# Layer normalisation scalars moved to GpSimd, and three transposes moved in TensorE's order, in a gated two-layer block

## Chip, cores and metric

One core of one Trainium2 chip. The metric is the device time of one execution in microseconds; the kernel before takes 338.75 us (median of 3 runs, 338.46 to 338.81).

## The reference, cut to what matters

Eight batches of 128 tokens with 256 channels, all float32, pass through two layers with a residual each time:

```
x = x + tanh(g_xattn[0]) * longconv(ctx, ctx, layernorm(x))        # per head of 8: causal conv of k*v outer products, times q
x = x + tanh(g_ffn[0])   * moe0(layernorm(x))                      # 64 experts, top 6, capacity 128, and a shared one
x = x + tanh(g_xattn[1]) * wkv(layernorm(x), ctx)                  # recurrence over 128 tokens, q turned to channels first
x = x + tanh(g_ffn[1])   * moe1(layernorm(x))                      # 8 experts, top 2, and a shared one

def layernorm(x): return (x - mean(x)) / sqrt(var(x) + 1e-5)
```

Each normalisation needs, for each token, `rs = (var + eps) ** -0.5` and `nb = -mean * rs`; ScalarE then makes `x * rs + nb`.

## The kernel before, in words

Each engine has its own program, in which instructions run in the order in which they are written; semaphores tie them. There is no planner: the order is written out by hand, with tables at the top of the file.

**First half, the long convolution.** Its work is in 32 units `k` (`UNITS`), 16 for each half of the batches. Unit `k` is pair of heads `v = k // 2` and channel tile `t = k % 2`. GpSimd makes the outer products z (`z_of(v)`, two instructions, L393; the first two are VectorE's), TensorE multiplies them with Toeplitz windows `tz` (`conv(k)`, L861 to L891: an even unit has two fp32 products, an odd one four), VectorE multiplies the result with q (`multiplied`, L1136) and sums over 8 columns (`summed`, L1143). `tz` comes in four transfers, in SyncE's queue with all other inputs; `conv(4)` needs the third (heads 4 to 7). `conv(k)` also waits for the product of unit k-4 (`prod_ok`, L880), as its bank is used again.

**q.** `stats_q(i)` on VectorE (L1090) takes mean and variance of a piece of the batches (`bn_stats`, `bn_aggr`), then `veq` = var + eps and `negmq` = -mean (L1101, L1102). GpSimd's `rstd_q` raises `veq` to -0.5 and multiplies; ScalarE's `q_normed` (L703) normalises; TensorE's `q_turn(b)` (L852) turns batch b to channels first, four batches at a time, in front of the units named in `Q_TURN` (L903 to L907); ScalarE's `q_turned` (L689) copies it out of PSUM. VectorE's first product of each half of the batches waits for four such copies.

**ScalarE's order in the first half** (L709 to L724, L806 to L808): normalise and copy q of batches 0 to 3, three small setups, normalise and copy q of batches 4 to 7, then `high0(0)` to `high0(4)`, then `normed(0)`, `turned(0)`, `exp0(0)`. `high0(i)` (L696) splits one eighth of the layer's weights `w0` in two instructions: the high part, and its negative, to which a DMA that GpSimd issues (`low0(i)`, L533) adds the weight, so that the low part is left.

```
            for b in range(HB, B):
                q_turned(b)
            for i in range(5):
                high0(i)
```

**Second half, the expert layers.** Batches go in four pairs `p`, for two layers: 8 stages `m`, in groups `g` (9 a stage in layer 0, 7 in layer 1), counted on by `q`. For each group TensorE runs `up(q)` (L981, 24 matmuls in three passes of high and low parts), ScalarE a Silu, VectorE products (`act_of`), ScalarE and GpSimd the split of the result (`high`, `low`), and TensorE `down(q - 6)` (L1014). Among the groups stand, at places from the tables `FIRST`, `LATER`, `LAYER1`, `WKV0` and others: the normalisation of the next pair (`stats` on VectorE L1159, `rstd` on GpSimd L545, `normed` on ScalarE L726, `pre` on TensorE L913, `turned` on ScalarE L742), its routing (`logits`, `exp0`, `sigmoid`, `best`, `chosen`, `places`, `weights`, `gT`), and the recurrence (`stats2` L1282, `rstd2` L551, `normed2` L734, `kT` L1020, `ek_of`, scans on VectorE, `divided` on GpSimd, `yT` on TensorE L1030, `add_y` on VectorE). `yt`, the recurrence's result that `yT` turns, is kept in the buffer `xn2`, so `normed2(p)` waits for `yT(p-1)` (L737). The last units of the convolution (22 to 31) stand between the first groups (`CONV_AT`), and `stats(1)` on VectorE ahead of `act_of(2)`, ahead of `weights0(0)`, whose result `gT(0)` turns.

TensorE's order around the first normalisation of layer 0 (L903 to L911, L1038 to L1045): units 0 to 17 with both q turns, `o_turn(0)`, `o_turn(1)`, units 18 to 21, `pre(0)`, unit 22, `logits(0)`, `up(0)`. `logits(0)` waits for `xT_hi`, which `turned(0)` makes.

Of the kernel before, what the change touches and what calls it, by code (L numbers as in the profile page):

```python
# [8 lines left out]
ALU = mybir.AluOpType  # L9
# [14 lines left out]
LN_EPS = 1e-5  # L24
ZR, PR = 3, 3
Z_DVE = ((0, 0), (0, 1))
PATCHED = 1
Q_TURN = (1, 10)
WARM = 30
SPARE = 412  # L30

# [2 lines left out]
Q_PIECES = ((0, 2), (2, 4), (4, 8))  # L34


TB = 2
# [11 lines left out]
QS = [n * NG0 if n <= NPAIR else NPAIR * NG0 + (n - NPAIR) * NG1 for n in range(STEPS + 1)]  # L49
# [145 lines left out]
def build(nc, small_d, x, ctx_t, ctx_rev, conv_pad, w0, w1, taps_d, gate_d, out):  # L195
    es = ExitStack()
    with es:
# [305 lines left out]
        def _(pool):  # L503
# [33 lines left out]

            def rstd_q(p):
                at = slice(TB * p, TB * (p + 1))
                pool.wait_ge(qvar_ok, 2 * (min(p, len(Q_PIECES) - 1) + 1))  # L540
                pool.tensor_tensor(rsq[:, at], veq[:, at], nhalf[:, at], ALU.pow).then_inc(qrstd_ok, 1)
                pool.wait_ge(qrstd_ok, p + 1)
                pool.tensor_tensor(nbq[:, at], negmq[:, at], rsq[:, at], ALU.mult).then_inc(qscale, 1)

            def rstd(n):  # L545
                pool.wait_ge(var_ok, 2 * (n + 1))
                pool.tensor_tensor(rs[:], ve[:], nhalf[:, 0:TB], ALU.pow).then_inc(rs_ok, 1)
                pool.wait_ge(rs_ok, n + 1)
                pool.tensor_tensor(nb[:], negm[:], rs[:], ALU.mult).then_inc(rstd_ok, 1)

            def rstd2(p):  # L551
                pool.wait_ge(var2_ok, 2 * (p + 1))
                pool.tensor_tensor(rs2[:], ve2[:], nhalf[:, 0:TB], ALU.pow).then_inc(rs2_ok, 1)
                pool.wait_ge(rs2_ok, p + 1)
                pool.tensor_tensor(nb2[:], negm2[:], rs2[:], ALU.mult).then_inc(rstd2_ok, 1)
# [288 lines left out]
        def _(pe):  # L844
# [48 lines left out]
            def o_turn(p):  # L893
                s = p // 2
                pe.wait_ge(oc_ok, HALF * (s + 1))
                if s == 0:
                    pe.wait_ge(qT_ok, B)
                for i in range(TB):
                    for t in range(NT):
                        mm = turn(M[p][:, i * C + t * P:i * C + (t + 1) * P], oc[s][:, t, TB * p + i - HB * s, :])  # L900
                mm.then_inc(oT_ps, 1)
# [139 lines left out]
            for q in range(QN + LAG):  # L1041
                m, g = place(min(q, QN - 1))
                if q < QN:
                    p, at, rec = m - 2, routing(m), recurrence(m)
                    up(q)  # L1045
                    if q == 2:
                        places(0)
                    if q == 3:
                        gT(0)
                    if 0 <= p < NPAIR and g == rec["kT"]:  # L1050
                        kT(p)
                    if m < STEPS - 1:
                        if g == at["norm"]:
                            pre(m + 1)
                        if g == at["logits"]:
                            logits(m + 1)
                        if m + 1 < NPAIR and g == at["places"]:
                            places(m + 1)
                        if g == at["gT"]:
                            gT(m + 1)  # L1060
                for k in CONV_AT.get(q, ()):
                    conv(k)
                if q == TURNED_AT:
                    o_turn(2)
                    o_turn(3)
                if q == TURNED_AT + 1:
                    down(TURNED_AT - LAG)
                if q >= LAG and q != TURNED_AT:
                    down(q - LAG)
                if (m, g) in Y_BEHIND:  # L1070
                    yT(Y_BEHIND[m, g])
                if q < QN and 0 <= p < 2 and g == QS[m + 1] - QS[m] - 1:
                    yT(p)


        @block.vector
        def _(dve):
# [12 lines left out]
            def stats_q(i):  # L1090
                first, end = Q_PIECES[i]
                dve.wait_ge(x_in[i], 16)
                for b in range(first, end):
                    dve.bn_stats(bstq[:, b, :], xs[:, b, :]).then_inc(qstep, 1)  # L1094
                dve.wait_ge(qstep, first + end)
                dve.sem_inc(passed_dve, 1)
                for b in range(first, end):
                    dve.bn_aggr(mvq[:, b, :], bstq[:, b, :]).then_inc(qstep, 1)
                dve.wait_ge(qstep, 2 * end)
                dve.sem_inc(passed_dve, 1)  # L1100
                dve.tensor_scalar(veq[:, first:end], mvq[:, first:end, 1], LN_EPS, None, ALU.add).then_inc(qvar_ok, 1)  # L1101
                dve.tensor_scalar(negmq[:, first:end], mvq[:, first:end, 0], -1.0, None, ALU.mult).then_inc(qvar_ok, 1)  # L1102

            def patch(hp):
                dve.wait_ge(d_in, 16)
# [53 lines left out]
            def stats(n):  # L1159
                if n < NPAIR:  # L1160
                    dve.wait_ge(x1_ok, n + 1 if n < 2 else NPAIR)
                else:
                    dve.wait_ge(x3_ok, n - NPAIR + 1)
                dve.sem_inc(passed_dve, 1)
                for i in range(TB):
                    dve.bn_stats(bst[:, i, :], xs[:, TB * (n % NPAIR) + i, :]).then_inc(ln_step, 1)  # L1166
                dve.wait_ge(ln_step, 4 * n + 2)
                dve.sem_inc(passed_dve, 1)
                for i in range(TB):
                    dve.bn_aggr(mv[:, i, :], bst[:, i, :]).then_inc(ln_step, 1)  # L1170
                dve.wait_ge(ln_step, 4 * n + 4)
                dve.sem_inc(passed_dve, 1)
                if n > 0:
                    dve.wait_ge(xn_ok, TB * n)
                dve.tensor_scalar(ve[:], mv[:, :, 1], LN_EPS, None, ALU.add).then_inc(var_ok, 1)
                dve.tensor_scalar(negm[:], mv[:, :, 0], -1.0, None, ALU.mult).then_inc(var_ok, 1)

            def add_conv(p):
                dve.wait_ge(oT_ps, p + 1)
# [102 lines left out]
            def stats2(p):  # L1282
                dve.wait_ge(x2_ok, p + 1)
                dve.sem_inc(passed_dve, 1)
                for i in range(TB):
                    dve.bn_stats(bst2[:, i, :], xs[:, TB * p + i, :]).then_inc(ln2_step, 1)
                dve.wait_ge(ln2_step, 4 * p + 2)
                dve.sem_inc(passed_dve, 1)
                for i in range(TB):
                    dve.bn_aggr(mv2[:, i, :], bst2[:, i, :]).then_inc(ln2_step, 1)  # L1290
                dve.wait_ge(ln2_step, 4 * p + 4)
                dve.sem_inc(passed_dve, 1)
                if p > 0:
                    dve.wait_ge(xn2_ok, TB * p)
                dve.tensor_scalar(ve2[:], mv2[:, :, 1], LN_EPS, None, ALU.add).then_inc(var2_ok, 1)
                dve.tensor_scalar(negm2[:], mv2[:, :, 0], -1.0, None, ALU.mult).then_inc(var2_ok, 1)

            def scan(dst, src):
                dve.tensor_tensor_scan(dst[:].rearrange("p t b r -> p (t b r)"),
# [186 lines left out]
```

## Time and profile before

| | us |
|---|---|
| median of 3 runs (lowest, highest) | 338.75 (338.46, 338.81) |
| profiled execution | 338.44 |
| its span | 336.7 |
| busy: TensorE | 328.7 (98%) |
| busy: VectorE | 218.2 (65%) |
| busy: GpSimd | 206.8 (61%) |
| busy: ScalarE | 179.0 (53%) |

PE is TensorE's matmuls, PEld its weight loads, DVE VectorE, ACT ScalarE, POOL GpSimd, SP SyncE. L12 is line 12 of the kernel. In a timeline a row is one instruction or several like ones merged (x4): its start, its time, the engine, the line, what it writes <- what it reads with shapes; in brackets how long the engine was idle ahead of it and for whom. Instructions overlap a little at their ends, so the next can start before the one in front is over. Helpers record under one line: L846 are all transposes, whatever their purpose, and a name such as `oc` or `xn` can be another tensor in the same memory (q normalised lies in `oc`, the recurrence's `yt` in `xn`). PEclk is the clock that TensorE was granted: 1.00 is 2.4 GHz, 0.50 is 1.2 GHz. The times are of one profiled execution.

### The profile page before, as it was taken

The page shows a single profiled execution, that of the slowest core. Times are in us where ns is not written, and L with a number is a line of the kernel's source. Part 1 is how long each engine was busy: PE and PEld are TensorE (multiplying, and loading weights), DVE is VectorE, ACT ScalarE, POOL GpSimd, SP SyncE. Part 2 cuts the span into 40 slices and gives each one's busy share as a digit, 9 for nine tenths or more (in the row PEclk, how much of TensorE's full clock was granted, in tenths as well). Part 3 has the DMA queues.
Part 4 walks back from the last instruction along what each step waited for, and adds up shares of the span by engine and source line. Part 5 has one row for each costly group of instructions (what it writes and reads, how often), then busy time and mean ns, then how long its engine had stood idle before and what let it go on. Part 6 is the DMA issues. An engine that isn't in the chain of part 4 may idle for free.

```text
span 336.7 us, 7032 instructions
## 1 busy us (share of the span) xinstructions
PE 328.7 (98%) x2626; PEld 320.4 (95%) x2626; DVE 218.2 (65%) x436; ACT 179.0 (53%) x284; POOL 206.8 (61%) x220
## 2 busy tenths in 40 slices
PE   6999899999999999999999999999999999999996
PEld 5888799999999999999999999999999999999996
DVE  4999999573644576967597673878398743522353
ACT  2359887352474368623866449563965226522232
POOL 4999689265883558737485757988694435333310
PEclk9999999999999999999999999999999999999999
DMA  5999999757542113220356741222120303042100
GB/s 148 331 412 389 234 216 212 153 133 238 154 136 65 33 29 106 61 66 0 98 156 189 228 134 40 62 64 53 28 78 20 96 16 95 31 81 54 41 33 31
DMA packets 27553, 39.95 MB, mean 119 GB/s; under 512 B 4288, under 2 KB 23424, under 8 KB 27520
## 3 DMA queue, kind: packets, MB, share of 16 engines
q1 hardware_dynamic: 26336, 32.93, 31.9%
q0 software_dynamic: 1152, 6.55, 9.6%
q8 instruction: 21, 0.34, 0.4%
q14 instruction: 12, 0.10, 0.1%
q10 hardware_dynamic: 32, 0.02, 0.0%
HBM read 38.12 MB, written 1.37 MB: 117 GB/s over the span
## 4 chain that ended last, share of the span: by engine, by line
PE 83%; DVE 10%; issue 4%; DMA 1%; DVEq 0%; ACT 0%; SPq 0%; ACTq 0%
PE U L981 48%; PE DN L1014 27%; DVE oc L1143 4%; PE M L846 3%; DVE prod L1136 2%; PE M L934 2%; DMA xs<-in_x 1%; DVE bstq L1094 1%; PE DN L889 1%; PE DN L890 1%; PE U L887 1%; PE U L890 1%; PE U L889 1%; PE DN L887 1%; DVE bst L1166 0%
## 5 line engine op out<-in xcount | busy, mean ns | idle before, releaser
L981 PE MATMUL U<-xT_hi,w_hi 128*128 128x256 f32 x488 | 127.2, 283 | 0.0
L981 PE MATMUL U<-xT_hi,w_lo 128*128 128x256 f32 x488 | 125.2, 280 | 0.0
L577 POOL TENSOR_TENSOR hT_lo<-av,hT_hi 128x512 fp32r<-128x512 f32 x55 | 75.7, 1376 | 55.8 <-ACT hT_hi L791 55.7
L981 PE MATMUL U<-xT_lo,w_hi 128*128 128x256 f32 x488 | 96.7, 280 | 0.0
L981 PEld LDWEIGHTS U<-xT_hi,w_hi 128*128 128x128 f32 x488 | 92.0, 189 | 0.6
L981 PEld LDWEIGHTS U<-xT_hi,w_lo 128*128 128x128 f32 x488 | 92.1, 189 | 0.2
L981 PEld LDWEIGHTS U<-xT_lo,w_hi 128*128 128x128 f32 x488 | 74.3, 188 | 0.0
L791 ACT ACTIVATE hT_hi<-av 128x512 fp32r<-128x512 f32 x60 | 37.9, 632 | 60.1 <-PE DN L1014 59.9
L1251 DVE TENSOR_TENSOR sil<-G,U 128x512 f32<-128x512 f32 x44 | 30.1, 684 | 56.0 <-PE U L981 48.9
L1014 PE MATMUL DN<-w_hi,hT_hi 128*128 128x256 f32 (+1 forms) x248 | 63.8, 290 | 0.1
L1014 PE MATMUL DN<-w_lo,hT_hi 128*128 128x256 f32 (+1 forms) x248 | 61.5, 281 | 0.0
L1014 PEld LDWEIGHTS DN<-w_hi,hT_hi 128*128 128x128 f32 (+1 forms) x248 | 46.8, 189 | 0.9 <-issue 0.6
L1014 PEld LDWEIGHTS DN<-w_lo,hT_hi 128*128 128x128 f32 (+1 forms) x248 | 46.7, 188 | 0.0
L1014 PE MATMUL DN<-w_hi,hT_lo 128*128 128x256 f32 (+1 forms) x248 | 39.7, 280 | 0.0
L772 ACT ACTIVATE U<-U 128x512 f32<-128x512 f32 x44 | 25.6, 581 | 21.7 <-PE U L981 21.6
L598 POOL TENSOR_TENSOR w_lo<-w_raw,w_hi 128x512 fp32r<-128x512 f32 x21 | 29.1, 1384 | 12.8 <-ACT w_hi L804 12.6
L1254 DVE TENSOR_TENSOR av<-sil,U 128x512 f32<-128x512 f32 x44 | 30.3, 688 | 6.4 <-ACT U L772 2.1
L1014 PEld LDWEIGHTS DN<-w_hi,hT_lo 128*128 128x128 f32 (+1 forms) x248 | 33.9, 189 | 0.0
L393 POOL TENSOR_TENSOR z<-cr 128x512 f32<-128x512 f32 x30 | 32.3, 1152 | 1.5 <-PE U L890 0.9
L1262 DVE TENSOR_TENSOR av<-sil,U 128x512 f32<-128x512 f32 x16 | 10.9, 683 | 23.4 <-PE U L981 18.4
L1143 DVE TENSOR_REDUCE oc<-prod 128x64 f32<-128x512 f32 x32 | 21.4, 674 | 0.0
L779 ACT ACTIVATE sil<-U 128x512 f32<-128x512 f32 x16 | 9.5, 594 | 14.8 <-PE U L981 14.8
(147 smaller groups left out, 481.0 us busy)
## 6 DMA issues: line engine op xcount, KB each, us to landing
G<-gate_rows SPq DMA_DIRECT2D x136, 64.0 KB, 2.1
w_raw<-in_w SPq DMA_DIRECT2D x8, 800.0 KB, 15.1
w_lo<-in_w POOLq DMA_DIRECT2D x8, 800.0 KB, 9.9
w_raw<-in_w SPq DMA_DIRECT2D x10, 512.0 KB, 4.3
G<-gate_rows SPq DMA_DIRECT2D x16, 128.0 KB, 3.1
tz<-taps_with_d SPq DMA_DIRECT2D x1, 1024.0 KB, 9.8
ct<-in_ctx_t SPq DMA_DIRECT2D x4, 256.0 KB, 4.9
out_x<-xs SPq DMA_DIRECT2D x8, 128.0 KB, 1.8
```

Of the source, the lines that this page charges most:

```text
L393: engine.tensor_tensor(z[:, t, v % ZR].rearrange("p (g j i) -> p g j i", j=HD, i=HD), rows.unsqueeze(3).to_broadcast(whole), rows.unsqueez ...
L577: pool.tensor_tensor(hT_lo[:, q % 2], av[:, q % AVR], hT_hi[:, q % 2].bitcast(F32), ALU.subtract).then_inc(hT_lo_ok, 1)
L598: pool.tensor_tensor(lo, raw, hi.bitcast(F32), ALU.subtract).then_inc(s1_lo, 1)
L772: act.activation(gate, gate, ACT.Silu).then_inc(sil_ok, 1)
L791: act.activation(hT_hi[:, q % 2].rearrange("p j k -> p (j k)"), av[:, q % AVR].rearrange("p j k -> p (j k)"), ACT.Copy).then_inc(hT_hi_ok, 1)
L846: return pe.transpose(dst, src, ident[:])
L981: mm = pe.matmul(dst, w[:, col + t * step:col + t * step + P], xp[:, n % 2, t, :], start=(i == 0), stop=(i == len(parts) - 1))
L1014: mm = pe.matmul(DN[:, i, 0:C], h[0:rows, q % 2, j, i * P:(i + 1) * P], w[0:rows, at:at + C], start=(g == 0 and k == 0 and (j, w) == parts ...
L1143: dve.tensor_reduce(oc[s][:, t, :, hp * 2 * HD:(hp + 1) * 2 * HD], prod[:, k % PR].rearrange("p (b r i) -> p b r i", b=HB, i=HD), AX.X, AL ...
L1251: dve.tensor_tensor(t, G[:, i % GR].rearrange("p j k -> p (j k)"), value, ALU.mult).then_inc(t_ok, 1)
L1254: dve.tensor_tensor(to, t, gate, ALU.mult).then_inc(av_ok, 1)
L1262: dve.tensor_tensor(to, t, value, ALU.mult).then_inc(av_ok, 1)
```

## The change

Four edits. The two small VectorE instructions behind each normalisation's `bn_aggr` go to GpSimd, in front of its power of -0.5, for q and for both kinds of normalisation behind; GpSimd now waits for the aggregates, and VectorE's aggregates wait, from the second pair on, for GpSimd's scale of the pair in front. The first four batches of q are turned in front of unit 2 (was 1), the last four in front of unit 13 (was 10). `yT(p)` of the pairs 0 and 1 stands ahead of the group's `down` (was behind it).

```diff
--- before.py
+++ after.py
@@ -25,7 +25,7 @@
 ZR, PR = 3, 3
 Z_DVE = ((0, 0), (0, 1))
 PATCHED = 1
-Q_TURN = (1, 10)
+Q_TURN = (2, 13)
 WARM = 30
 SPARE = 412
 
@@ -537,18 +537,31 @@
 
             def rstd_q(p):
                 at = slice(TB * p, TB * (p + 1))
-                pool.wait_ge(qvar_ok, 2 * (min(p, len(Q_PIECES) - 1) + 1))
+                pool.wait_ge(qstep, 2 * Q_PIECES[min(p, len(Q_PIECES) - 1)][1])
+                pool.tensor_scalar(veq[:, at], mvq[:, at, 1], LN_EPS, None, ALU.add).then_inc(qvar_ok, 1)
+                pool.tensor_scalar(negmq[:, at], mvq[:, at, 0], -1.0, None, ALU.mult).then_inc(qvar_ok, 1)
+                pool.wait_ge(qvar_ok, 2 * (p + 1))
                 pool.tensor_tensor(rsq[:, at], veq[:, at], nhalf[:, at], ALU.pow).then_inc(qrstd_ok, 1)
                 pool.wait_ge(qrstd_ok, p + 1)
                 pool.tensor_tensor(nbq[:, at], negmq[:, at], rsq[:, at], ALU.mult).then_inc(qscale, 1)
 
             def rstd(n):
+                pool.wait_ge(ln_step, 4 * (n + 1))
+                pool.tensor_scalar(ve[:], mv[:, :, 1], LN_EPS, None, ALU.add).then_inc(var_ok, 1)
+                if n > 0:
+                    pool.wait_ge(xn_ok, TB * n)
+                pool.tensor_scalar(negm[:], mv[:, :, 0], -1.0, None, ALU.mult).then_inc(var_ok, 1)
                 pool.wait_ge(var_ok, 2 * (n + 1))
                 pool.tensor_tensor(rs[:], ve[:], nhalf[:, 0:TB], ALU.pow).then_inc(rs_ok, 1)
                 pool.wait_ge(rs_ok, n + 1)
                 pool.tensor_tensor(nb[:], negm[:], rs[:], ALU.mult).then_inc(rstd_ok, 1)
 
             def rstd2(p):
+                pool.wait_ge(ln2_step, 4 * (p + 1))
+                pool.tensor_scalar(ve2[:], mv2[:, :, 1], LN_EPS, None, ALU.add).then_inc(var2_ok, 1)
+                if p > 0:
+                    pool.wait_ge(xn2_ok, TB * p)
+                pool.tensor_scalar(negm2[:], mv2[:, :, 0], -1.0, None, ALU.mult).then_inc(var2_ok, 1)
                 pool.wait_ge(var2_ok, 2 * (p + 1))
                 pool.tensor_tensor(rs2[:], ve2[:], nhalf[:, 0:TB], ALU.pow).then_inc(rs2_ok, 1)
                 pool.wait_ge(rs2_ok, p + 1)
@@ -1063,14 +1076,14 @@
                 if q == TURNED_AT:
                     o_turn(2)
                     o_turn(3)
+                if q < QN and 0 <= p < 2 and g == QS[m + 1] - QS[m] - 1:
+                    yT(p)
                 if q == TURNED_AT + 1:
                     down(TURNED_AT - LAG)
                 if q >= LAG and q != TURNED_AT:
                     down(q - LAG)
                 if (m, g) in Y_BEHIND:
                     yT(Y_BEHIND[m, g])
-                if q < QN and 0 <= p < 2 and g == QS[m + 1] - QS[m] - 1:
-                    yT(p)
 
 
         @block.vector
@@ -1096,10 +1109,6 @@
                 dve.sem_inc(passed_dve, 1)
                 for b in range(first, end):
                     dve.bn_aggr(mvq[:, b, :], bstq[:, b, :]).then_inc(qstep, 1)
-                dve.wait_ge(qstep, 2 * end)
-                dve.sem_inc(passed_dve, 1)
-                dve.tensor_scalar(veq[:, first:end], mvq[:, first:end, 1], LN_EPS, None, ALU.add).then_inc(qvar_ok, 1)
-                dve.tensor_scalar(negmq[:, first:end], mvq[:, first:end, 0], -1.0, None, ALU.mult).then_inc(qvar_ok, 1)
 
             def patch(hp):
                 dve.wait_ge(d_in, 16)
@@ -1165,15 +1174,11 @@
                 for i in range(TB):
                     dve.bn_stats(bst[:, i, :], xs[:, TB * (n % NPAIR) + i, :]).then_inc(ln_step, 1)
                 dve.wait_ge(ln_step, 4 * n + 2)
+                if n > 0:
+                    dve.wait_ge(rstd_ok, n)
                 dve.sem_inc(passed_dve, 1)
                 for i in range(TB):
                     dve.bn_aggr(mv[:, i, :], bst[:, i, :]).then_inc(ln_step, 1)
-                dve.wait_ge(ln_step, 4 * n + 4)
-                dve.sem_inc(passed_dve, 1)
-                if n > 0:
-                    dve.wait_ge(xn_ok, TB * n)
-                dve.tensor_scalar(ve[:], mv[:, :, 1], LN_EPS, None, ALU.add).then_inc(var_ok, 1)
-                dve.tensor_scalar(negm[:], mv[:, :, 0], -1.0, None, ALU.mult).then_inc(var_ok, 1)
 
             def add_conv(p):
                 dve.wait_ge(oT_ps, p + 1)
@@ -1285,15 +1290,11 @@
                 for i in range(TB):
                     dve.bn_stats(bst2[:, i, :], xs[:, TB * p + i, :]).then_inc(ln2_step, 1)
                 dve.wait_ge(ln2_step, 4 * p + 2)
+                if p > 0:
+                    dve.wait_ge(rstd2_ok, p)
                 dve.sem_inc(passed_dve, 1)
                 for i in range(TB):
                     dve.bn_aggr(mv2[:, i, :], bst2[:, i, :]).then_inc(ln2_step, 1)
-                dve.wait_ge(ln2_step, 4 * p + 4)
-                dve.sem_inc(passed_dve, 1)
-                if p > 0:
-                    dve.wait_ge(xn2_ok, TB * p)
-                dve.tensor_scalar(ve2[:], mv2[:, :, 1], LN_EPS, None, ALU.add).then_inc(var2_ok, 1)
-                dve.tensor_scalar(negm2[:], mv2[:, :, 0], -1.0, None, ALU.mult).then_inc(var2_ok, 1)
 
             def scan(dst, src):
                 dve.tensor_tensor_scan(dst[:].rearrange("p t b r -> p (t b r)"),
```

## Rows read from the trace of the kernel before

**Rows 1.** Waits of the whole run, TensorE alone: in total, times, longest us

```profile
PE M L846 <- POOL anti L515: 2.4, 1, 2.4
```

**Rows 2.** Stretches: us; busy PE, PEld, DVE, ACT, POOL; PEclk; DMA share, GB/s

```profile
60.00:333.60 273.60, 272.95 (x2308) 270.70 (x2306) 165.88 (x317) 139.89 (x235) 159.35 (x153) 1.00 0.30 84
333.60:336.70 3.10, 0.20 (x2) 0.00 (x0) 0.88 (x2) 0.00 (x0) 0.00 (x0) 1.00 0.24 85
```

**Rows 3.** Timeline of VectorE, last piece of q: start, us, instruction

```profile
17.43 0.38 DVE L1098 BATCH_NORM_AGGREGATE mvq<-bstq 128x2 f32<-128x6 f32 x4
17.96 0.62 DVE L1101 TENSOR_SCALAR veq<-mvq 128x4 f32<-128x4 f32 x1
...
18.56 0.68 DVE L1136 TENSOR_TENSOR prod<-U,qt 128x512 f32<-128x512 f32 x1
```

**Rows 4.** Timelines of VectorE and TensorE, stats(1) and gT(0)

```profile
54.20 1.70 DVE L1175 TENSOR_SCALAR ve<-mv 128x2 f32<-128x2 f32 x1
...
58.00 0.41 PE L846 MATMUL M<-ident,g_tok 128*64 128x128 f32 x2 [0.24 <-DVE g_tok L1232]
```

**Rows 5.** Timeline of GpSimd, units of z and the first nb

```profile
21.34 4.03 POOL L393 TENSOR_TENSOR z<-cr 128x512 f32<-128x512 f32 x4
...
38.52 0.19 POOL L549 TENSOR_TENSOR nb<-negm,rs 128x2 f32<-128x2 f32 x1
```

**Rows 6.** Timeline of TensorE and VectorE, first q turn

```profile
9.29 0.60 PE L846 MATMUL M<-ident,oc 128*128 128x128 f32 x4
...
11.03 0.69 DVE L1136 TENSOR_TENSOR prod<-U,qt 128x512 f32<-128x512 f32 x1 [0.29 <-ACT qt L693]
```

**Rows 7.** Timeline of TensorE, units 4 to 13

```profile
14.50 0.73 PEld L887 LDWEIGHTS U<-z,tz 128*128 128x128 f32 x4 [0.25 <-DMA tz<-taps_with_d]
...
22.38 0.60 PE L846 MATMUL M<-ident,oc 128*128 128x128 f32 x4
...
23.25 1.03 PE L887 MATMUL U<-z,tz 128*128 128x256 f32 x4
...
26.71 0.59 PE L889 MATMUL U<-z,tz 128*128 128x256 f32 x2
```

**Rows 8.** Timeline of ScalarE, from the second q turn to xT_hi

```profile
22.80 0.66 ACT L693 ACTIVATE qt<-M 128x256 f32<-128x256 f32 x2 [0.22 <-PE M L846]
...
23.87 1.56 ACT L699 ACTIVATE w_hi<-w_raw 128x1600 fp32r<-128x1600 f32 x1
...
37.44 1.54 ACT L701 ACTIVATE w_lo<-w_hi 128x1600 fp32r<-128x1600 f32 x1
38.88 1.08 ACT L731 ACTIVATE xn<-xs,nb,rs 128x256 f32<-128x256 f32 x2
...
41.20 0.59 ACT L745 ACTIVATE xT_hi<-M 128x512 fp32r<-128x512 f32 x1
```

**Rows 9.** Timeline of TensorE, from unit 21 to the logits

```profile
39.25 0.59 PE L890 MATMUL DN<-z,tz 128*128 128x256 f32 x2
40.02 0.66 PE L846 MATMUL M<-ident,xn 128*128 128x128 f32 x4 [0.17 <-ACT xn L731]
41.42 1.10 PE L887 MATMUL DN<-z,tz 128*128 128x256 f32 x4 [0.75 <-DVE prod L1136]
42.36 1.00 PE L934 MATMUL M<-small,xT 128*128 128x64 f32 x8
```

**Rows 10.** Timelines of TensorE and ScalarE, yT(0) and kT(1)

```profile
158.82 0.36 PE L1014 MATMUL DN<-w_hi,hT_hi 128*128 128x256 f32 x1
...
160.31 0.60 PE L846 MATMUL M<-ident,xn 128*128 128x128 f32 x4
162.15 0.66 PE L846 MATMUL M<-ident,xn 128*128 128x128 f32 x4 [0.54 <-ACT xn L739]
...
161.01 1.09 ACT L739 ACTIVATE xn<-xs,nb,rs 128x256 f32<-128x256 f32 x2 [1.53 <-PE M L846]
```

**Rows 11.** Timeline of TensorE, warm-up transposes

```profile
2.37 5.06 PE L846 MATMUL M<-ident 128*128 128x128 f32 x30 [2.37 <-POOL anti L515]
```

## The prediction

> **What bounds the kernel now.** I read the waits by engine first, TensorE's alone. It waits six times in 336.7 us: 2.4 us for GpSimd's constants at the start [rows 1], once for VectorE's first z, and four times, 0.2 to 0.75 us each, which stand in brackets in the timelines below. The table of stretches says the same: from 60.0 to 333.6 us TensorE is busy 272.95 of 273.60 us [rows 2]. So behind 60 us only two things can change the time: one of TensorE's few gaps there, or a later arrival at 60 us. Ahead of 60 us the chain of waits runs over VectorE (in each of the 16 units of the first half a product and a reduction) and reaches TensorE again at about 41 to 58 us. The question is when TensorE reaches the first `pre`, the logits and the first group of layer 0. For this I read the timelines of TensorE, ScalarE and VectorE side by side, 8 to 60 us.
>
> **Epsilon and sign on GpSimd.** Thirty small VectorE instructions go (2 in each of 3 pieces of q, 8 `stats`, 4 `stats2`), thirty-two come on GpSimd. On VectorE such a pair is cheap or dear with what GpSimd does: behind the last piece's four `bn_aggr` (done at 17.81) `veq` takes 0.62 us and the next product starts only at 18.56 [rows 3]; in `stats(1)` `ve` alone takes 1.70 us [rows 4]. On GpSimd an operation on two elements costs 0.19 us [rows 5]; I take 0.3 us for a pair with its wait, between 0.16 (they overlap fully) and 0.6 us (two operations and a self wait of 0.1 each). In the chain of one normalisation this replaces a pair of about the same length, so the exchange is nought there, plus or minus 0.3. By the Trainium skill (GPSIMD Engine Reference, Key points) VectorE is structurally about twice as fast for elementwise work, which speaks against the move; the rows with 0.62 and 1.70 us on VectorE disagree, as the pair there costs more than on GpSimd, and in the sum TensorE hides either figure.
>
> What VectorE gains: 0.6 to 0.7 us at `stats_q(2)`, about 0.25 at `stats(0)`, 1.7 at `stats(1)`. The last is what TensorE waits for at `gT(0)`: 0.24 us [rows 4]. More than this gap can't be won there, as TensorE is busy up to it. Term: -0.24. The new waits on `rstd_ok` and `rstd2_ok` ahead of `bn_aggr` ask for the normalisation one pair earlier, finished a stage ago; queued behind them are the aggregates and the next `act_of`; cost nought. GpSimd's waits on `ln_step` take the place of those on `var_ok` and come sooner.
>
> **First q turn, unit 1 to unit 2.** Now it starts at 9.29 and VectorE's first product follows at 11.03, 1.74 later [rows 6]. VectorE loses two pairs in `stats_q(0)` and `(1)`, so z and `conv(0)` start up to 0.6 us sooner, but `conv(1)` (1.73 us, as below) now stands ahead of the turn: turn at about 10.4, first product at 12.1 instead of 11.03. VectorE then runs its seven steps without a gap and reaches `stats_q(2)` at about 16.3 (15.9 before), which its own saving of 0.7 turns into -0.3 by the fifth product. TensorE doesn't gain: `conv(4)` waits for the Toeplitz rows of heads 4 to 7, whose transfer releases it at 14.50 [rows 7], in the same place of SyncE's queue as before. Cost on the path: nought, with a small bank of -0.3 on VectorE.
>
> **Second q turn, unit 10 to unit 13.** This is the step that I think decides. TensorE now reaches it at 22.38, and with eight transposes at 0.109 us it takes 0.87 us, up to 23.25 [rows 7]. From 14.50 on TensorE has no gap worth naming, and `conv(4)` is held by a transfer, so units 4 to 9 end at 22.38 in the new order too; the units 10, 11 and 12 stand ahead of the turn and last from 23.25 to 26.71, 3.46 us [rows 7] (an even unit 0.87, an odd one 1.73). New start of the turn: 22.38 + 3.46 = 25.84. Its banks and products are no matter; its reader is. ScalarE's program is in order: four copies of q from 22.80, then five pairs of copies for `w0` (`high0(0)` to `high0(4)`), then `normed(0)`. The first piece starts at 23.87, right behind the last copy of q; the last one starts its second half at 37.44 and is done at 38.98; `normed(0)` starts at 38.88 without a gap [rows 8]. So ScalarE is full from 22.80 to 39.96, and each microsecond by which the turn is late arrives at `normed(0)`: 38.88 + 3.46 = 42.34. GpSimd's `nb` is done at 38.71 now [rows 5], so the two arrive together today, and what VectorE and GpSimd gain or lose here is covered by 3 us.
>
> TensorE's `pre(0)` goes from 40.02 to 43.48. Ahead of it TensorE ends `conv(21)` at 39.84, so it idles for 3.6 us. Part is given back: today `conv(22)` waits 0.75 us for VectorE's product 20 and starts at 41.42; then that product is long done and the unit follows `pre(0)` at once, 43.92 to 44.79. The logits need ScalarE's `xT_hi`, done at 41.79 today and at 45.25 then; they start at 45.31 where they start at 42.36 now [rows 8, 9]. Term: +2.95. Everything between the logits and 60 us shifts with it; VectorE's chain (sigmoid, best, chosen) shifts by about 2.5 and has 1.7 less to do in it, so it doesn't fall behind. Also moved: `low0(0)` to `low0(2)`, whose accumulating DMAs wait for ScalarE's second halves, and with them, in GpSimd's queue, z of the units 18 to 21. With the pieces ready at about 30.4, 33.4 and 36.4 and 1.0 us for a z [rows 5], those z are done at about 32.3, 33.3, 35.3 and 36.3; the units start at 34.5, 35.4, 37.1 and 38.0, so 1.7 us are left. None of TensorE's six waits is for the low weights' landing. Bounds of the term: below 2.4 (the turn comes half a microsecond sooner), above 3.5 (nothing given back).
>
> **yT ahead of down.** TensorE turns the result of pair 0 at 160.31, behind a `down` from 158.82. ScalarE's `normed2(1)` waits for it (its buffer is the one that is turned) and starts at 161.01, after 1.53 us idle; TensorE then waits 0.54 us for it at 162.15 [rows 10]. With the turn 1.4 us earlier the stall goes; GpSimd's scale for that pair is then the later input of `normed2(1)`, by about 0.2, with 1 us to spare. Its own input (`divided`, a unit earlier) is ready. The other `yT` has no gap behind it. Term: -0.54, between nought and that, as there is no other wait of TensorE after 60 us.
>
> **Sum**, against the profiled execution (span 336.7, its own time 338.44): +2.95 - 0.24 - 0.54 = +2.17, so 340.6. The median of the runs is 338.75, 0.3 above that execution; on this scale the forecast is 340.9. Everything else is covered by TensorE at 99.8%.
>
> **Rivals.** (a) *TensorE's clock falls in the new gap.* The granted clock is 1.00 (2.4 GHz) in every stretch, also in the last, where TensorE is idle for 2.9 of 3.1 us [rows 2]; the new gap of 3.6 us is longer than any in the trace. What the low level costs is seen at the start: 30 transposes in 5.06 us [rows 11], where 30 at 0.109 take 3.3; 1.8 us lost. With this behind 43.5 us the time is 342.7, and 344.3 if the low stretch lasts twice as long. For it: length of the gap, and a further 0.5 us gap ahead of the logits. Against: a gap of nearly this length shows no fall. Chance 0.22. The Trainium skill (TensorE: Matmul & The Clock Gate, Why this matters for your kernels) warns of idle gaps between bursts of matmuls, behind which the array runs at half its clock; the idle end of this trace shows no such fall.
> (b) *The other side: ScalarE's late copies don't reach TensorE.* That takes that the turn is reached by about 22.4 after all, or that `high0` isn't what holds `normed(0)`. Then VectorE's savings count: about 0.5 at product 20 and `pre(0)`, 0.24 at `gT(0)`, 0.54 at `kT(1)`: 338.75 - 1.3 = 337.5. It decides at ScalarE's first copy of q: if later than 23.5, this is out. For it: VectorE's and GpSimd's chain ends at the same moment as ScalarE's, 38.7 against 38.9. Against: ScalarE's copies show no gap in which 3.46 us could go. Chance 0.10.
> (c) *It comes to nothing*: half of the delay is taken up by ScalarE, and the gains of (b) pay the rest; within 0.7 us of before. I see no place for it. Chance 0.06.
> (d) *GpSimd becomes late*: the added pairs hold `hT_lo` or z behind them. 32 instructions at 0.15 to 0.2 us on an engine with slack before nearly each of its waits; at worst a few tenths at the first groups, inside the range of the main case.
>
> **How the numbers follow.** Main case 0.62 at 340.9, own range 340.2 to 341.7. From 339.4 to 343.2 holds it with the nearer half of (a) and the upper edge of (c), about 8 in 10. A measurement here can tell 0.2%, 0.7 us. Slower by more: main case and (a), 0.84, and some of (c): 0.85. Same 0.04, faster 0.11.
>
> **What would show it.** ScalarE's copies of q at about 26.3 instead of 22.8; `high0(0)` at about 27.3; `normed(0)` at about 42.3; TensorE idle between 39.8 and 43.5 with ScalarE's `xn` as releaser; logits at about 45.3; no wait at `gT(0)` and none at `kT(1)`; `conv(4)` still at about 14.5 behind a transfer. Wrong, if `normed(0)` starts ahead of 40 us, or if TensorE's granted clock is below 1.00 behind the gap, in which case (a) holds.

## The result, and the profile after

The changed kernel takes 341.85 us (median of 6 executions, 340.56 to 343.39) against 338.71 (6 executions) of the kernel before, 1.0103 times as long, with a 95% interval of 1.008 to 1.0125: slower by 3.5 us. The profiled execution takes 341.89, its span is 340.2.

**Waits of TensorE, whole run of the changed kernel** (in total, times, longest us; to set beside [rows 1]):

```profile
PE M L859 <- ACT xn L744: 3.6, 1, 3.6
PE M L859 <- POOL anti L515: 2.4, 1, 2.4
PE U L900 <- DMA tz<-taps_with_d: 0.6, 1, 0.6
PE DN L1027 <- DVE xs L1271: 0.4, 1, 0.4
PE U L900 <- DVE z L393: 0.3, 1, 0.3
```

Lines have moved: L846 is L859, L1014 is L1027. The first row, 0.17 us before [rows 9], is nearly as long as the whole loss: a transpose waits 3.6 us for ScalarE's `xn`. The smaller parts, worked out below, nearly cancel. The waits of 0.24 for `g_tok` [rows 4] and of 0.54 for the recurrence's `xn` [rows 10] are gone.

**Timeline of ScalarE, changed kernel**, answering to [rows 8]:

```profile
26.25 0.66 ACT L706 ACTIVATE qt<-M 128x256 f32<-128x256 f32 x2 [2.22 <-PE M L859]
...
27.33 1.56 ACT L712 ACTIVATE w_hi<-w_raw 128x1600 fp32r<-128x1600 f32 x1
...
40.90 1.54 ACT L714 ACTIVATE w_lo<-w_hi 128x1600 fp32r<-128x1600 f32 x1
42.35 1.08 ACT L744 ACTIVATE xn<-xs,nb,rs 128x256 f32<-128x256 f32 x2
...
45.12 0.59 ACT L758 ACTIVATE xT_hi<-M 128x512 fp32r<-128x512 f32 x1
```

ScalarE idles 2.22 us until TensorE has turned q, and from there every row of [rows 8] up to `normed(0)` comes 3.45 to 3.47 us later: 22.80 to 26.25, 23.87 to 27.33, 38.88 to 42.35. Nothing in between gives way. `xT_hi` is 3.92 us late, as TensorE's transposes in front of it are slow.

**Timeline of TensorE, changed kernel**, answering to [rows 7] and [rows 9]:

```profile
14.51 1.13 PE L900 MATMUL U<-z,tz 128*128 128x256 f32 x4 [0.58 <-DMA tz<-taps_with_d]
...
25.84 0.60 PE L859 MATMUL M<-ident,oc 128*128 128x128 f32 x4
...
39.24 0.59 PE L903 MATMUL DN<-z,tz 128*128 128x256 f32 x2
43.48 1.12 PE L859 MATMUL M<-ident,xn 128*128 128x128 f32 x4 [3.64 <-ACT xn L744]
44.39 1.91 PE L900 MATMUL DN<-z,tz 128*128 128x256 f32 x4
46.09 1.13 PE L947 MATMUL M<-small,xT 128*128 128x64 f32 x8
```

Unit 4 is still held by its transfer until 14.5. The four transposes behind the gap take 1.12 us where they took 0.66, and unit 22 takes 1.91 instead of 1.10.

**Stretches of the changed kernel** (columns as in [rows 2]) say why:

```profile
39.80:43.40 3.60, 0.04 (x1) 0.00 (x0) 2.65 (x5) 3.57 (x4) 2.46 (x3) 0.93 1.03 208
43.40:46.50 3.10, 3.02 (x12) 2.62 (x12) 0.16 (x1) 1.11 (x3) 0.69 (x1) 0.53 1.05 209
46.50:50.00 3.50, 3.50 (x24) 3.24 (x24) 3.06 (x7) 2.71 (x4) 3.50 (x5) 1.00 0.84 169
```

The granted clock, third column from the right, is 0.53 in the stretch behind the idle one and 1.00 again behind 46.5: 1.2 GHz for about 3 us.

The shift of TensorE's landmarks, worked out from the two timelines, is a good way to see where such a difference is made:

| landmark | before | after | shift |
|---|---|---|---|
| `pre(0)` | 40.02 | 43.48 | 3.46 |
| `logits(0)` | 42.36 | 46.09 | 3.73 |
| `gT(0)` | 58.00 | 61.47 | 3.47 |
| last `o_turn` | 74.89 | 78.23 | 3.34 |
| `pre(2)` | 94.75 | 98.66 | 3.91 |
| `gT(2)` ahead of `yT(0)` | 158.68 | 162.68 | 4.00 |
| `kT(1)` | 162.15 | 165.45 | 3.30 |
| logits of stage 5 | 215.90 | 219.09 | 3.19 |
| last `gT` | 293.57 | 297.03 | 3.46 |

One step of it isn't in the forecast at all, the 0.6 us between 75 and 95. **Timelines of GpSimd and TensorE there, changed kernel:**

```profile
92.09 1.29 POOL L581 TENSOR_TENSOR av<-av,G 128x512 f32<-128x512 f32 x1 [1.63 <-DMA G<-gate_rows]
...
93.99 1.29 POOL L590 TENSOR_TENSOR hT_lo<-av,hT_hi 128x512 fp32r<-128x512 f32 x1
...
95.33 0.75 PE L1027 MATMUL DN<-w_hi,hT_lo 128*128 128x256 f32 x4
```

GpSimd waits for a group's gate rows, so its `hT_lo` is done at 95.28, and TensorE's `down`, whose matmul in front started at 94.92, goes on with the low parts only at 95.33. Matmuls of `down` otherwise start 0.12 us apart, so about 0.3 us are lost here; the other 0.3 us arise between the last `o_turn` (78.23) and the next `gT` (87.50), and no single wait in the trace accounts for them.

The row of 0.4 in the table of waits is a later wait of `down`, for VectorE's `add` of stage 4. It can be followed back to the recurrence of the last pair. **Timelines of ScalarE before, then of ScalarE, VectorE and TensorE in the changed kernel, stage 4:**

```profile
236.16 1.09 ACT L739 ACTIVATE xn<-xs,nb,rs 128x256 f32<-128x256 f32 x2 [2.76 <-PE M L846]
```

```profile
239.57 1.09 ACT L752 ACTIVATE xn<-xs,nb,rs 128x256 f32<-128x256 f32 x2 [3.05 <-POOL nb L568]
...
248.04 0.69 DVE L1259 TENSOR_TENSOR av<-sil,U 128x512 f32<-128x512 f32 x1 [0.40 <-ACT U L785]
...
265.56 0.36 PE L1027 MATMUL DN<-w_hi,hT_hi 128*128 128x256 f32 x1 [0.40 <-DVE xs L1271]
```

Before, `normed2(3)` waits for TensorE and starts 0.69 us behind its transposes (235.47). Now it waits for GpSimd's `nb`, behind the added pair, and starts 0.98 us behind them (238.59). ScalarE has no gap from there to its activation at 247.43; VectorE waits 0.40 us for that one, and its `add` starts at 264.67, 3.44 us later than before where TensorE is 3.15 later.

**Timelines of TensorE and ScalarE, changed kernel**, answering to [rows 10]:

```profile
162.90 0.60 PE L859 MATMUL M<-ident,xn 128*128 128x128 f32 x4
...
165.45 0.60 PE L859 MATMUL M<-ident,xn 128*128 128x128 f32 x4
...
163.84 1.09 ACT L752 ACTIVATE xn<-xs,nb,rs 128x256 f32<-128x256 f32 x2 [0.37 <-POOL nb L568]
```

`yT(0)` stands ahead of `down`, `kT(1)` waits for nobody. ScalarE's releaser is now GpSimd's `nb`.

### The profile page after: what moved, and what is told of

It reads as the page before. It is cut to its first block, busy times and chain, and to the rows that moved or that the text cites. A ratio compares the mean times of both kernels' runs of the same rounds, so it can differ in the third digit from the quotient of the medians.

```text
span 340.2 us, 7019 instructions
## 1 busy us (share of the span) xinstructions
PE 329.7 (97%) x2626; PEld 321.4 (94%) x2626; DVE 207.1 (61%) x406; ACT 179.7 (53%) x284; POOL 214.9 (63%) x252
## 4 chain that ended last, share of the span: by engine, by line
PE 74%; ACT 8%; DVE 5%; issue 4%; POOL 4%; DMA 4%; SPq 0%; DVEq 0%; POOLq 0%; ACTq 0%
PE U L994 41%; PE DN L1027 22%; PE M L859 2%; ACT w_lo L714 2%; DMA tz<-taps_with_d 2%; ACT w_hi L712 2%; PE M L947 2%; PE DN L900 2%; PE U L900 1%; POOL av L581 1%; POOL hT_lo L590 1%; PE DN L902 1%; PE DN L903 1%; PE U L903 1%; PE U L902 1%
## 5 line engine op out<-in xcount | busy, mean ns | idle before, releaser
L1027 PE MATMUL DN<-w_hi,hT_hi 128*128 128x256 f32 (+1 forms) x248 | 64.0, 290 | 0.5 <-DVE xs L1271 0.4
L1027 PE MATMUL DN<-w_lo,hT_hi 128*128 128x256 f32 (+1 forms) x248 | 61.5, 281 | 0.0
L1027 PEld LDWEIGHTS DN<-w_hi,hT_hi 128*128 128x128 f32 (+1 forms) x248 | 46.8, 189 | 1.4 <-issue 1.1
L1027 PEld LDWEIGHTS DN<-w_lo,hT_hi 128*128 128x128 f32 (+1 forms) x248 | 46.7, 188 | 0.0
L1027 PE MATMUL DN<-w_hi,hT_lo 128*128 128x256 f32 (+1 forms) x248 | 39.8, 281 | 0.1
L1027 PEld LDWEIGHTS DN<-w_hi,hT_lo 128*128 128x128 f32 (+1 forms) x248 | 33.9, 189 | 0.3 <-POOL hT_lo L590 0.3
L572 POOL TENSOR_TENSOR xT_lo<-xT,xT_hi 128x512 fp32r<-128x512 f32 x8 | 11.2, 1398 | 12.2 <-ACT xT_hi L758 12.2
```

The costliest lines, as they stand in the source:

```text
L572: pool.tensor_tensor(xT_lo[:, n % 2], xT[:], xT_hi[:, n % 2].bitcast(F32), ALU.subtract)\
L1027: mm = pe.matmul(DN[:, i, 0:C], h[0:rows, q % 2, j, i * P:(i + 1) * P], w[0:rows, at:at + C], start=(g == 0 and k == 0 and (j, w) == parts ...
```

## The experiments

Times are medians; each is set against the kernel before on the same chip, whose median lies between 338.61 and 338.97 us. Timelines, waits and stretches are of one profiled execution each. The labels e1 to e11 are used in the text behind.

**The second q turn alone (e1)** (kernel before):

```diff
-Q_TURN = (1, 10)
+Q_TURN = (1, 13)
```

> The kernel before with the second q turn alone in front of unit 13. My theory (ScalarE's queue carries the late turn on): copies of q from 26.3 us, normed(0) at 42.3, logits at 45.3 or, where the granted clock falls in the gap, about 46; no gain of 0.24 at gT(0) and none of 0.54 at kT(1); 338.7 + 2.95 = 341.7 without a fall of the clock, about 342.5 with one. Rival (the loss comes from the moves to GpSimd): 338.7, unchanged.

Measured: 342.06 (341.94 to 342.16, 4 executions), before 338.61, ratio 1.0104 (1.0091 to 1.0117). **Waits of TensorE and stretches, second turn alone:**

```profile
PE M L846 <- ACT xn L731: 3.6, 1, 3.6
...
PE M L846 <- ACT xn L739: 0.5, 1, 0.5
PE M L934 <- ACT xT_hi L745: 0.3, 1, 0.3
```

```profile
39.80:43.40 3.60, 0.28 (x2) 0.00 (x0) 3.49 (x6) 3.57 (x4) 2.02 (x3) 1.00 1.05 214
43.40:46.50 3.10, 2.48 (x17) 2.03 (x17) 1.23 (x2) 1.34 (x3) 0.92 (x1) 1.00 1.04 213
```

One number in a table makes the whole loss. Logits come at 45.55, +3.19 (0.23 of it is the transfer of unit 4, later in this execution). In this profiled execution the clock is at 1.00 behind the same gap of 3.6 us, and TensorE instead waits 0.3 us for `xT_hi` (forecast 0.5 for that case). The three other executions have a granted mean of 0.994 or 0.995, like those of the changed kernel, so the clock fell in them too, though where isn't recorded; they are only 0.05 to 0.22 us longer than this one. One thing that was expected of this run missed: TensorE's wait at `gT(0)` is gone here too, although VectorE keeps its pairs.

**The gap filled (e2)** (changed kernel):

```diff
+            pe.wait_ge(x1_ok, 1)
+            for i in range(30):
+                turn(TURN[:, i % 4 * P:(i % 4 + 1) * P], ident[:])
             pre(0)
```

> The changed kernel with 30 transposes of the identity (3.3 us of work at 0.109 us each) in TensorE's gap ahead of pre(0). If the fall of the granted clock in the gap costs what the timelines say (logits at 46.09 against 45.31 as forecast), the clock stays 1.00, logits come at about 45.3 and the time is about 340.6, with the spread between executions gone. Rival (the clock costs nothing, other waits make the 341.85): 341.8 as before.

Measured: 341.02 (340.3 to 341.29, 5 executions), ratio 1.0071 (1.0059 to 1.0083). **Stretches, gap filled:**

```profile
39.80:43.40 3.60, 3.56 (x32) 3.24 (x30) 3.09 (x6) 3.57 (x4) 2.67 (x3) 1.00 1.02 204
43.40:46.50 3.10, 2.47 (x17) 2.02 (x17) 1.22 (x2) 1.35 (x3) 0.91 (x1) 1.00 1.02 203
```

TensorE is busy with transposes that nobody reads, and the clock stays at 1.00, with a granted mean of 0.999 or 1.00 in all five executions. The medians, 341.85 and 341.02, differ by 0.8 us, the ratios, 1.0103 and 1.0071, by 1.1 us, with intervals that just overlap; the time lies between the theory's 340.6 and the rival's 341.8. The timelines show the same: from `pre(0)` to the logits TensorE takes 2.61 us in the changed kernel and 1.83 here (43.72 to 45.55), 1.84 in e1; the intervals alone don't prove it. What is left over the kernel before, 2.4 us, is the late ScalarE less what the other edits give.

**The second turn back at unit 10 (e3)** (changed kernel):

```diff
-Q_TURN = (2, 13)
+Q_TURN = (2, 10)
```

> The changed kernel with the second q turn in front of unit 10 again. Theory: GpSimd's longer rstd_q has q normalised at 24.0 instead of 22.6 us, so TensorE stalls about 1.2 us in the turn; high0(0) starts at about 25.0, normed(0) at about 40.1, logits at about 43.0; 338.7 + 0.65 - 0.24 - 0.54 = 338.6, no fall of the clock. Rival (the GpSimd part is itself what costs): 341 or more.

Measured: 338.56 (337.98 to 339.72, 12 executions), before 338.61, ratio 1.0003 (0.9995 to 1.0012). **Timelines of TensorE and ScalarE, turn at unit 10:**

```profile
23.41 0.93 PE L859 MATMUL DN<-ident,oc 128*128 128x128 f32 x4 [0.35 <-ACT oc L719]
...
24.81 1.55 ACT L712 ACTIVATE w_hi<-w_raw 128x1600 fp32r<-128x1600 f32 x1
...
39.83 1.08 ACT L744 ACTIVATE xn<-xs,nb,rs 128x256 f32<-128x256 f32 x2
```

The turn does stall, as q comes late from GpSimd, but for 0.35 us and not the 1.2 expected, and the whole rest of the change then breaks even. So about 3.4 of the 3.5 us (1.0103 less 1.0003) are the place of this one turn; later by three units it doesn't stall, and costs more.

**yT alone (e4)** (kernel before; the two lines of `yT(p)` stand ahead of `down`):

> The kernel before with yT ahead of down alone. Theory: TensorE's wait of 0.54 us at kT(1) is gone, all else unchanged: 338.2. Rival (the gap is filled by something else, or down is late for it): 338.7.

Measured: 337.81 (337.22 to 339.12, 11 executions), ratio 0.9981 (0.9968 to 0.9994): faster than both. **Timeline of ScalarE, yT alone:**

```profile
159.63 1.09 ACT L739 ACTIVATE xn<-xs,nb,rs 128x256 f32<-128x256 f32 x2
161.06 0.63 ACT L791 ACTIVATE hT_hi<-av 128x512 fp32r<-128x512 f32 x1 [0.33 <-PE DN L1014]
```

`normed2(1)` starts 1.4 us sooner than in [rows 10], and no wait for it is left in TensorE's list. Nor is the wait at `gT(0)`, which this edit doesn't touch: it comes and goes with small differences ahead of it (unit 4 starts 0.49 us later in this execution).

**Epsilon and sign alone (e5)** (changed kernel with `Q_TURN = (1, 10)` and `yT` behind `down`):

> Epsilon and sign on GpSimd alone, both q turns and yT as before. Theory: ScalarE has q normalised about 1 us later for batches 2 and 3 (10.4 against 9.4) and 1.4 us later for 6 and 7 (24.0 against 22.6), so TensorE stalls in both q turns; the first stall pushes unit 3 past the transfer of 14.5 by about 0.6 us, the second costs about 1.3; against it -0.5 in VectorE's chain and -0.24 at gT(0): 339 to 339.8. Rival (VectorE's time is all that counts): 337.9.

Measured: 339.95 (339.76 to 340.2, 5 executions), before 338.65, ratio 1.0038 (1.0026 to 1.005): slower, and just above the range expected. **Timeline of TensorE, epsilon and sign alone:**

```profile
23.11 0.60 PE L859 MATMUL M<-ident,oc 128*128 128x128 f32 x4
24.32 0.93 PE L859 MATMUL DN<-ident,oc 128*128 128x128 f32 x4 [0.60 <-ACT oc L719]
```

The first turn delays unit 4 and all behind it (the second turn comes at 23.11 instead of 22.38), and the second turn waits again. GpSimd's four small pairs for q lie on the path at these places.

**The first turn alone (e6)** (kernel before with `Q_TURN = (2, 10)`):

> The kernel before with the first q turn alone in front of unit 2. Theory: without VectorE's saved pairs z is not sooner, the first product comes at about 12.8 (11.03 before, 12.03 in the changed kernel), stats_q(2) about 1 us later, and VectorE's chain carries that 1 us to pre(0): 339.7. Rival (hidden behind the transfer that holds unit 4): 338.7.

Measured: 340.83 (339.04 to 341.85, 6 executions), ratio 1.006 (1.0039 to 1.0081). **Timeline of VectorE, and waits of TensorE, first turn alone:**

```profile
12.83 1.29 DVE L1136 TENSOR_TENSOR prod<-U,qt 128x512 f32<-128x512 f32 x2 [2.18 <-ACT qt L693]
```

```profile
PE DN L1014 <- POOL hT_lo L577: 0.9, 1, 0.9
PE DN L887 <- DVE prod L1136: 0.8, 1, 0.8
```

The first part is as expected: product at 12.83, TensorE 1.10 us late from the second turn on. It then loses another 1.06 us between 84 and 97, mostly by a wait for `hT_lo` that nothing in the edit explains directly, and so ends above the 339.7 expected. It is the wait from the changed kernel, larger.

**ScalarE's order (e7)** (changed kernel; one piece of `w0` is split later):

```diff
-HIGH0_AT = {0: (5,), 1: (6,), 2: (7,)}
+HIGH0_AT = {0: (4,), 1: (5,), 2: (6,), 3: (7,)}
...
-            for i in range(5):
+            for i in range(4):
                 high0(i)
```

(`low0` on GpSimd likewise: `LOW0_AT = {1: (4,), 2: (5,), 3: (6,), 4: (7,)}`.)

> The changed kernel with one thing more: the fifth piece of w0 is split behind the first Silu and not ahead of normed(0) (the pieces 5 to 7 one group later each). Theory (ScalarE's queue alone makes the loss): normed(0) at about 39.5 instead of 42.35, no gap of 3.6 us on TensorE, logits at about 42.5, clock 1.00; 338.7 + 0.1 - 0.24 - 0.6 = 337.9. Rival (the late turn costs in another way too): 339.5 or more.

Measured: 340.51 (339.94 to 343.63, 6 executions), ratio 1.0078 (1.0047 to 1.0109). The time lies in the rival's range; the mechanism of the theory is there and the gain isn't. **Timeline of ScalarE, waits and stretches of TensorE and timeline of GpSimd, ScalarE's order:**

```profile
39.50 1.09 ACT L743 ACTIVATE xn<-xs,nb,rs 128x256 f32<-128x256 f32 x2
```

```profile
PE DN L1026 <- POOL hT_lo L590: 2.6, 1, 2.6
...
PE M L858 <- ACT xn L743: 0.7, 1, 0.7
```

```profile
91.80:94.60 2.80, 0.23 (x2) 0.02 (x1) 0.00 (x0) 0.00 (x0) 2.67 (x4) 1.00 0.20 66
94.60:99.50 4.90, 4.89 (x28) 4.89 (x29) 1.38 (x2) 2.30 (x4) 4.62 (x7) 0.65 0.37 97
```

```profile
91.42 1.27 POOL L581 TENSOR_TENSOR av<-av,G 128x512 f32<-128x512 f32 x1 [4.23 <-DMA G<-gate_rows]
```

`normed(0)` is at 39.50, the gap of 3.6 us is 0.7, the logits come at 42.47 (42.36 before): the queue of ScalarE is settled as the carrier of the late turn. But 2.6 us are lost later, again in `hT_lo`, behind gate rows for which GpSimd waits 4.23 us (1.05 before). And the clock, expected at 1.00, falls behind that wait: from 94.61 to `pre(2)` at 99.53 TensorE takes 4.92 us, where e10 below, at full clock, takes 3.42 for the same work (93.75 to 97.17). So this fall costs 1.5 us. The profiled execution took 342.80 us, well above the median; the longest, 343.63, also has a mean clock of 0.995, and the four at 0.999 or 1.00 lie between 339.94 and 340.71.

**The same with the turn in front of unit 12 (e8):**

> As the scalar order, and the second q turn in front of unit 12. Theory: q normalised is ready (24.0) before TensorE comes to the turn (25.0), ScalarE is free at 38.5, GpSimd's nb at about 38.7 sets normed(0); pre(0) at 39.9, logits at about 41.7: 337.3, less than both kernels. Rival (the later low parts of w0 hold up(7) or a down): above 338.

Measured: 341.55 (340.91 to 341.92, 4 executions), ratio 1.0084 (1.0071 to 1.0097). The logits are at 42.33, and not at the 41.7 expected; `hT_lo` costs 2.2 us, and the clock falls behind that wait too (the granted mean of this execution is 0.994). The rival's time held: a late `down` and the slow clock behind it take it all.

**Two pieces early (e10)** (as e7, with `HIGH0_AT = {0: (4, 5), 1: (6,), 2: (7,)}`, `LOW0_AT = {1: (4, 5), 2: (6,), 3: (7,)}`):

> As the scalar order, but the fifth and sixth piece of w0 are both split behind the first Silu, and the last two at their places of before, so that GpSimd's last accumulating transfer isn't issued at 62.1 us beside the gate rows' loads (57.5 before). Theory (those loads, late by their neighbour, make the wait of 2.6 us for hT_lo that took the gain away): the issue comes at about 59, the wait for hT_lo shrinks below 1 us, time 338 to 339. Rival (the 2.6 us come from elsewhere): 340.5 as the scalar order.

Measured: 339.93 (338.76 to 341.76, 12 executions), ratio 1.003 (1.0013 to 1.0046). **Waits of TensorE, two pieces early:**

```profile
PE DN L1026 <- POOL hT_lo L590: 1.6, 1, 1.6
PE M L858 <- ACT xn L743: 0.7, 1, 0.7
```

The last accumulating transfer was issued at 61.51, not at 59, the wait shrank to 1.6, not below 1, and the time is 339.93, not 338 to 339: about half of what was expected, in the expected direction. What orders the runs better is SyncE's queue, in which the gate rows, then three loads of `w1` and two of values (2 MB), then the rows of group 7 stand. From the profiles:

| run | gate rows stored | loads of `w1` issued | apart | wait for `hT_lo` |
|---|---|---|---|---|
| before | 58.85 | 78.44 | 19.6 | none |
| norms only (e9) | 58.63 | 78.59 | 20.0 | none |
| changed | 62.29 | 82.60 | 20.3 | 0.3 |
| first turn alone | 59.95 | 80.47 | 20.5 | 0.9 |
| two pieces early | 59.96 | 80.94 | 21.0 | 1.6 |
| ScalarE's order | 58.82 | 81.20 | 22.4 | 2.6 |

The runs that the table leaves out fit: e1 to e5 have 19.4 to 20.1 us and no such wait in the list, e8 22.3 us and 2.2. Why the loads are issued later isn't shown; one step earlier GpSimd waits for the stage's first gate rows, 1.85 us before and 5.65 in ScalarE's order.

**The loads of w1 behind the rows of group 8 (e11)** (as e7):

```diff
-                    if n == 0 and g == TURNED_AT:
+                    if n == 0 and g == NG0 - 1:
```

> The scalar order (e7) with SyncE's loads of w1 and the values (2 MB) behind the gate rows of group 8 instead of ahead of those of group 7. Theory: GpSimd's wait of 4.2 us for the rows of group 7 comes from standing behind these loads; without them in front it shrinks below 1 us, the wait of 2.6 us for hT_lo goes, the clock stays at 1.00, and the gain of about 2.6 us at the logits is kept: about 338. Rival (the rows are late whatever stands ahead, or the first halves of w1 are then late): above 339.5.

Measured: 344.55 (343.97 to 347.5, 6 executions), ratio 1.0183 (1.0152 to 1.0215). **Waits of TensorE, w1 behind the rows:**

```profile
PE U L993 <- DVE av L1258: 4.1, 1, 4.1
...
PE M L858 <- ACT xn L743: 0.7, 1, 0.7
```

The wait for `hT_lo` is gone altogether, and with it GpSimd's for the rows of group 7: standing behind 2 MB of loads was its cause. The time rose, since the loads (issued at 86.65) now stand ahead of the next stage's gate rows (first load at 95.99), and an `up` waits 4.1 us for a product that needs them. Against the expectation the clock didn't stay at 1.00 either: all six executions have a mean of 0.985 to 0.995. The order of the queue is what that stretch hangs on in these runs.

**Norms only (e9)**: epsilon and sign on GpSimd for `stats` and `stats2`, on VectorE for q as before, both turns as before, `yT` ahead of `down`.

> Epsilon and sign on GpSimd for the eight stats and four stats2 but not for q; both q turns as before; yT ahead of down. Theory: q normalised is as early as before, so no stall in the q turns and ScalarE's copies at 22.8; VectorE's pair in stats(0) gives about 0.2 at unit 22, gT(0) 0.24, kT(1) 0.5 to 0.8: 337.4 to 337.7, below both kernels and a little below yT alone (337.81). Rival (a group of gate rows comes late, as in three of the runs so far): 338.5 or more.

Measured: 337.51 (337.12 to 338.72, 12 executions), before 338.97, ratio 0.9956 (0.9941 to 0.9971). **Waits of TensorE, norms only:**

```profile
PE U L897 <- DVE z L393: 0.5, 1, 0.5
PE DN L1024 <- DVE xs L1272: 0.4, 1, 0.4
PE M L856 <- ACT xn L741: 0.3, 1, 0.3
```

This beats both kernels; over `yT` alone its ratio is lower by 0.25%, with intervals that just overlap, so a gain of the norms on GpSimd isn't shown. The waits at `gT(0)` and `kT(1)` are gone, as they are in e4; a wait of 0.3 or 0.4 for VectorE's `add` of stage 4 has come, as in every run with the norms on GpSimd (e2, e3, e5, e7 to e11) and in none without (e1, e4, e6). In each of the former `normed2(3)` waits for GpSimd's `nb`, in each of the latter, as before, for TensorE.

## Why the prediction held, and where its steps missed

**Second q turn, +2.95: held, with its whole chain.** Turn at 25.84 (forecast 25.84), `high0(0)` at 27.33 (27.3), `normed(0)` at 42.35 (42.34), `pre(0)` at 43.48 (43.48). e1 shows that this edit alone makes the loss, and e7 that the way goes over ScalarE's queue: with one piece of `w0` less in it the gap on TensorE is 0.7 us. At the logits the forecast +2.95 holds for a full clock: e1 and e2 have +3.19, of which 0.23 is their later unit 4.

The median, 341.85, lies above the main case's own range of 340.2 to 341.7 and inside the wider one of 339.4 to 343.2.

**Rival (a), the clock: given too small a chance, and priced too high.** The forecast took as likeliest that the clock stays. In the profiled execution it fell, so by the prediction's own sign (a clock below 1.00 behind the gap) rival (a), given 0.22, is what happened; of the six executions only the one of 340.56 has a granted mean of 1.00; the others have 0.995 or 0.99. The price was put at 1.8 us from the warm-up; at the logits it is 3.73 - 2.95 = 0.78. (Its 344.3 for a stretch twice as long should, by these terms, read 344.5.) Between `pre(0)` and the logits 2.61 us pass instead of the forecast 1.83: the transposes and unit 22 take longer, but part of that lies where TensorE, in e1 and e2, waits for `xT_hi`. The slow clock first eats the slack behind the gap. Where there is no slack, as behind the wait for `hT_lo` in e7, a fall costs 1.5 us, close to the 1.8 of the forecast: the size was right for a full engine, and the place was misread. The one execution at full clock, 340.56, equals the main case's 340.6 in part by chance, as the forecast lacks waits of about 0.9 us that are named below and execution times of the kernel before alone spread by 2 us (337.88 to 340.02). By the Trainium skill (TensorE: Matmul & The Clock Gate, Why this matters for your kernels) a gap between bursts brings the half clock; the trace of the changed kernel agrees (0.53), the profiled execution of e1 with the same 3.6 us doesn't (1.00).

**Epsilon and sign.** At `gT(0)` the shift falls by 0.26 (forecast 0.24), but that isn't shown to be this edit's. From the logits to `gT(0)` TensorE takes 15.54 us both in e1, without the edit, and in e2, with it, against 15.64 before: where TensorE comes 3 us later the wait is gone by itself, and it is gone in e4 as well. The agreement of this term is luck. The pair on GpSimd takes 0.6 us from the first start to the power (37.78 to 38.38 for pair 0), the upper end of the bounds and twice the 0.3 taken. In the changed kernel that is hidden, as forecast; with the turns where they were it isn't (e5: +1.3 us), since four such pairs stand ahead of ScalarE's normalised q. And in stage 4 the pair stands ahead of `normed2(3)`, which starts 0.29 us later behind TensorE's transposes than before (0.98 less 0.69). So the exchange in the chain of one normalisation, put at nought plus or minus 0.3, was nought at `rstd(0)`, where the late turn hides it, and 0.3 in stage 4, where nothing does; the forecast looked at the first place alone. By the Trainium skill (GPSIMD Engine Reference, Key points) VectorE is about twice as fast for elementwise work. For q the runs agree that it is the better engine (e5, e3); for the norms e9 shows neither a loss nor a gain beyond its interval over e4.

**First turn.** First product at 12.03 (12.1), `stats_q(2)` at 16.21 (16.3), next product at 18.05: the bank on VectorE was 0.5, not 0.3. Unit 4 at 14.51. Alone, without VectorE's saved pairs, the edit costs (e6).

**yT.** Forecast -0.54; the shift falls from 4.00 to 3.30, so -0.70. Alone 0.6 us by the ratio and 0.8 by the medians (e4).

**What was missing.** (d) put waits behind GpSimd at a few tenths, and was right in size. `hT_lo` did cost 0.3, but by gate rows that come late in SyncE's queue, not by the added pairs (e1, which has none, loses 0.2 us between `gT(1)` and `pre(2)` too). The 0.3 us at the `add` of stage 4 are by the added pair, on a way (`normed2(3)`, ScalarE's activations, `add`) that no step had. Sum for the profiled execution: 2.95 + 0.78 - 0.26 - 0.70 + 0.57 (75 to 95 us) + 0.3 = 3.6, less 0.1 of small gains between 61 and 75 us, against 3.5 measured.

Left open: what decides from one execution to the next whether the clock falls behind the same gap (by the granted means it fell in five of six executions of the changed kernel and in three of four of e1); why those of e1 are hardly longer for it; and what makes the loads of `w1` late.

## What to carry to other kernels

Where an engine's program is full from one instruction to another, moving what its head waits for moves all the rest by the same amount, however harmless the step looks on the engine that issues it: read the next reader's queue, not the wait that the move removes. A stall of a third of a microsecond in the right place (the turn at unit 10) can be cheaper than none three units later. And where a gain at the start disappears, look for the first shared queue behind it: here loads of 2 MB stood between gate rows, and being 1 to 3 us later in that queue took back up to the whole gain. Price a fall of the clock by what stands behind it: a slow stretch cost 0.8 us where TensorE would in part have waited anyway, and 1.5 us where it wouldn't.

## What the runs showed of the hardware

- TensorE idle for 3.6 us: the granted clock of the stretch behind was 0.53 in the profiled execution of the changed kernel and 1.00 in that of e1, with the same gap; with transposes in the gap it was 1.00. By the granted means most executions of both kernels had a slow stretch. In e7 it was 0.65 behind a wait of 2.6 us.
- An instruction of VectorE on two elements, `ve`, took from 0.17 to 1.70 us before, the 1.70 beside GpSimd's long products of z; on GpSimd such an instruction took 0.22 us beside an idle VectorE and up to 0.56 us beside VectorE's own z in the changed kernel. Moving it takes a wait off VectorE, but a pair with its two semaphore waits is 0.6 us long there.
